# Three small edits to a decoder layer: the low gate product in two column tiles, a table load issued by another engine, and the first keys doubled by shuffles

## The chip, the cores and the metric

The kernel runs on one core of a Trainium2 chip. The metric is the device time of one execution in microseconds. Fewer is better.

## What is computed

One decoder layer on 2048 tokens of width 256, all in float32: `x = x + attn(LN(x))`, `x = x + xattn(LN(x), ctx)`, `x = x + moe(LN(x))`. The first part is the one that most of the change touches:

```
q = silu(x @ Wq); k_raw = x @ Wk; v = x @ Wv          # 16 heads of 16
z = cumlogsumexp([0, k_raw]); k = exp(k_raw - z[1:]); g = z[:-1] - z[1:]
q, k = [q cos, q sin], [k cos, k sin]                  # each head doubled from 16 to 32 columns, angle by position
o = gated linear attention(q, k, v, g)                 # in chunks, with a carried state
gate = sigmoid(x @ Wg1 @ Wg2)                          # 256 -> 16 -> 256
o = o * gate; o = o * rsqrt(mean(o * o) + 1e-6) * norm_w; return o @ Wo
```

The second part is attention over 1601 context rows with 16 heads. The third scores each token against 16 experts, takes the best four, and adds the weighted outputs of their networks (256 to 1024 to 256, with GELU).

## The kernel before

The program is written instruction by instruction, with a queue for each engine and semaphores between them. It has three stages.

The first stage (up to 214 us in the profile) is the linear attention. It takes the tokens in four blocks of 512 (`NB`), transposed, so that features lie on partitions. In each block, TensorE makes keys, queries, values and the gate; ACT and VectorE make exponentials and running sums (`key_sums`, a scan along the tokens). The running sum over one block feeds the `divisors` of the queries, `inverse` on ACT turns these into reciprocals (a logarithm and an exponential), and `scaled_queries`, `doubled_queries` and `rotated_queries` on VectorE make the operand `qc`. The keys are exponentials `ek` of two tiles of 128 features. Each head must appear twice, so SP copies `ek` into `ekd` by 32 small DMAs for each block (`doubled_keys`), and POOL multiplies `ekd` by the table `rope` into `kf` (`rotated_keys`). Then four chunks of 128 tokens follow: `scores`, `masked`, `turned_keys`, `outer`, `values`, `new_state`, `gated`. The output product of a block (`output`) runs in the next block, between the gate and the first scores. Its weights are `a_wos`, the product of `a_wo` and the norm weights, made once on VectorE before the blocks.

The gate of a block is `gate_low` on TensorE (256 features to 16, two matmuls that accumulate in one PSUM tile; a float32 matmul appears as two instructions, or passes, in the trace), a copy to `g1` on ACT, and `gate_high` (16 rows to 256). TensorE's order is `variance`, `gate_low`, `gate_high`, then `output` of the block before, then `scores`.

Beside block 0, before the loop over blocks, the keys of the context are made for the second stage: `context_keys` on TensorE and ACT, `key_lengths` on TensorE (two column tiles of 32 columns), and `longest_key` on VectorE, four times each. POOL splits them into three bfloat16 parts (`key_parts`) between its other work, and SP stores the parts. TensorE starts the first queries only when the fourth `longest_key` is done (`k_lmax`).

The second stage is the attention over the context (to about 662 us). The third stage routes the tokens: each chosen pair of token and expert gets a place in a table `slot_rows` in DRAM. 52 indirect DMAs from POOL write the first tokens into it, 128 entries of 8 bytes each. The last tokens don't go that way: VectorE and ACT build one-hot matrices, and TensorE multiplies them (`s_prod`, 12 steps). SP loads the table back into `slots` (128 rows of 2056 bytes) when the scatters have landed, VectorE adds the sum of the products to it, and from then on POOL gathers the rows of each of 79 tiles (`gather`) while TensorE multiplies (`gathered`, `first`, `second`). Before the first of them TensorE runs `idle_products`, which use nothing and change nothing. SP's order before the load of `slots` is: weights of expert 0 into both buffers, then, when the list of tiles is known, for each of the first two tiles a conditional reload of both weight arrays.

Of the kernel before, what the change touches and what calls it, by code (L numbers as in the profile page):

```python
# [7 lines left out]
ALU = mybir.AluOpType  # L8
# [11 lines left out]
H = 16  # L20
# [58 lines left out]
def decoder_layer(nc, d):  # L79


    with ExitStack() as ctx:
# [72 lines left out]
        with ExitStack() as st, nc.Block() as block:  # L155
# [11 lines left out]
            a_wo = sba("a_wo", [P, KD, D])  # L167
            a_wg1 = sba("a_wg1", [P, KD, H])
            a_wg2 = sba("a_wg2", [H, D])
            a_nw = sba("a_nw", [P, KD])  # L170
# [10 lines left out]
            v_hd = sba("v_hd", [P, NC, H, 32])  # L181
            g1 = sba("g1", [H, BLK])
            gs = sba("gs", [P, KD, BLK])
# [27 lines left out]
            s_ek = sema("ek"); s_alp = sema("alp"); s_z0 = sema("z0"); s_zz = sema("zz"); s_kf = sema("kf")  # L211
            s_qps = sema("qps"); s_eq = sema("eq"); s_qs = sema("qs"); s_qd = sema("qd"); s_ekd = [sema("ekd_%d" % f) for f in range(FT)]; s_ald = sema("ald"); s_rq = sema("rq"); s_lq = sema("lq"); s_rr = sema("rr")
            s_qf = sema("qf")
# [24 lines left out]
            @block.sync  # L238
            def _(sp):
                def context(i, own):  # L240
                    sp.dma_start(ctx_t[:, :, own], d["ctx_t"][:, :, own]).then_inc(ld_cq[i], 16)

                sp.dma_start(x_wk[:], d["x_wk"]).then_inc(ld_ctx, 16)
                context(0, slice(0, KPART))
                sp.dma_start(const[:, 0:1, :], d["const"][:, 0:1, :]).then_inc(ld_x0, 16)
                sp.dma_start(x_t[:, :, 0:BLK], d["x_t"][:, :, 0:BLK]).then_inc(ld_x0, 16)
                sp.dma_start(x_bk[:], d["x_bk"]).then_inc(ld_ctx, 16)
                context(1, slice(KPART, KEYP))
                sp.dma_start(const[:, 1:6, :], d["const"][:, 1:6, :]).then_inc(ld_const, 16)
                sp.dma_start(a_wk[:], d["a_wk"]).then_inc(ld_wk, 16)  # L250
                for dst, name in ((a_wv, "a_wv"), (a_wg1, "a_wg1"), (a_wq, "a_wq"), (a_wg2, "a_wg2"), (a_wo, "a_wo"), (a_nw, "a_nw")):
                    sp.dma_start(dst[:], d[name]).then_inc(ld_aw, 16)
                sp.dma_start(rope[:, :], d["rope"]).then_inc(ld_rope, 16)
                sp.dma_start(x_t[:, :, BLK:N], d["x_t"][:, :, BLK:N]).then_inc(ld_rope, 16)
                for dst, name in ((x_wv, "x_wv"), (x_wo, "x_wo"), (x_wq, "x_wq"), (x_bq, "x_bq"), (x_bo, "x_bo")):
                    sp.dma_start(dst[:], d[name]).then_inc(ld_xw, 16)
                doubled_keys(sp, 0)
                sp.wait_ge(k_neg, 2)
                sp.dma_start(n_dram.rearrange("(p n) -> p n", p=P), minus[:]).then_inc(k_out, 16)
                for i in range(NB):  # L260
                    sp.wait_ge(kp1, i + 1)
# [12 lines left out]

            @block.gpsimd
            def _(pool):
                def rotated_keys(i):
                    for f in range(FT):
                        pool.wait_ge(s_ekd[f], 128 * (i + 1))
                        pool.tensor_tensor(kf[:, i % 2, f, :], ekd[:, f, :], rope[:, i * BLK:(i + 1) * BLK], ALU.mult).then_inc(s_kf, 1)  # L280
# [36 lines left out]
            def _(act):  # L317
# [24 lines left out]
                def exp_keys(i, t):  # L342
                    act.wait_ge(s_ngm, KD * i + t + 1)
                    if i > 0:
                        act.wait_ge(s_zz, KD * (i - 1) + t + 1)
                        act.wait_ge(s_ekd[2 * t], 128 * i)
                        act.wait_ge(s_ekd[2 * t + 1], 128 * i)
                    act.activation(ek[:, t, :], psum[:, k_bank(i, t), :], ACT.Exp, bias=ngm[:, t:t + 1]).then_inc(s_ek, 1)
# [23 lines left out]
                def gate_low(i):  # L372
                    act.wait_ge(s_h1, i + 1)
                    act.activation(g1[:], psum[0:H, 6, :], ACT.Copy).then_inc(s_g1, 1)

# [41 lines left out]
                for i in range(NB):  # L417
# [4 lines left out]
                    exp_queries(i, 1)  # L422
                    plain_values(i, 0)
                    inverse(i, 0)
                    plain_values(i, 1)
                    inverse(i, 1)
                    squares(i + 1)
# [17 lines left out]
            def _(dve):  # L445
# [35 lines left out]
                def carried_state(i):  # L481
                    if i > 0:
                        dve.wait_ge(s_st, (NC + 1) * i)
                    for e in range(2):
                        dve.stream_shuffle(alpd[:, :, e], alp[:], twice[e]).then_inc(s_ald, 1)
                    dve.wait_ge(s_ald, 2 * i + 2)
                    dve.tensor_tensor(st8[:, 0], st8[:, 0], alpd[:].rearrange("p t e -> p (t e)").unsqueeze(2).to_broadcast([P, FT, 64]),
# [63 lines left out]
                def longest_key(i):  # L551
                    dve.wait_ge(k_lps, i + 1)
                    dve.tensor_reduce(k_len4[:, i:i + 1], psum[0:HR, 0, 0:KPART], AX_X, ALU.max).then_inc(k_lmax, 1)

                dve.memset(ones[:], 1.0).then_inc(set_up, 1)
                dve.memset(eps_ln[:], LN_EPS).then_inc(set_up, 1)
# [13 lines left out]
                longest_key(2)  # L570
                dve.wait_ge(ld_aw, 16 * 6)
                for k in range(KD):
                    dve.tensor_scalar(a_wos[:, k, :], a_wo[:, k, :], a_nw[:, k:k + 1], None, ALU.mult).then_inc(s_wos, 1)
                dve.wait_ge(s_wos, 2 + KD)
                longest_key(3)
                dve.wait_ge(ld_const, 16)
                dve.wait_ge(ld_rope, 16 * 2)
                for i in range(NB):
                    more = i + 1 < NB
                    carried_sum(i)  # L580
                    for t in range(KD):
                        key_sums(i, t)
                    divisors(i, 0)
# [10 lines left out]
                    rotated_queries(i, 1)  # L594
                    normalised(i + 1)
                    if i > 0:
                        residual(i - 1)
# [11 lines left out]
            def _(pe):  # L609
# [31 lines left out]
                def gate_low(i):  # L641
                    pe.wait_ge(s_vpl, 2 * i + 1)
                    for k in range(KD):
                        mm = pe.matmul(psum[0:H, 6, :], a_wg1[:, k, :], xa[:, i % 2, k, :], start=k == 0, stop=k == KD - 1)
                    mm.then_inc(s_h1, 1)
# [13 lines left out]

                def output(i):  # L660
                    pe.wait_ge(s_on, i + 1)
                    for t in range(KD):
# [99 lines left out]
                key_lengths(2)  # L762
                context_keys(3)
                key_lengths(3)
                pe.wait_ge(ld_aw, 16 * 6)
                pe.wait_ge(k_lmax, NB)
                pe.wait_ge(s_wos, 2 + KD)
                pe.wait_ge(ld_rope, 16 * 2)
                for i in range(NB):
                    more = i + 1 < NB  # L770
                    if i > 0:
                        pe.wait_ge(s_am, 2 * NC * i)
                    else:
                        pe.wait_ge(s_ek, KD)
                    queries(i, 0)
                    queries(i, 1)
                    mean(i + 1)
# [10 lines left out]
                    if i > 0:  # L788
                        output(i - 1)
                    scores(i, 0)  # L790
                    for c in range(NC):
# [62 lines left out]
        with ExitStack() as st:  # L854
# [465 lines left out]
            def _(sp):  # L1320
# [48 lines left out]
                for a in range(2):  # L1369
# [4 lines left out]
                    load_w2(e, a, new)  # L1374
                sp.wait_ge(s_scat, 16 * ((NB - 1) * NC + SENT) * TOPK)
                sp.dma_start(slots[:], slot_rows.rearrange("(p t) c -> p (t c)", p=P)).then_inc(l_slots, 16)
                next_w1(0, 0)
# [8 lines left out]
            def _(pool):  # L1386
                prepare_pool(pool)
                pool.wait_ge(s_pad, 16)
                for j in range(NB):
# [11 lines left out]
                    for c in range(NC if j < NB - 1 else SENT):  # L1401
                        for k in range(TOPK):
                            pool.indirect_dma_start(out=slot_rows, out_offset=bass.IndirectOffsetOnAxis(ap=slot_i[:, c, k:k + 1].bitcast(U32), axis=0),  # L1403
                                                    in_=entry[:, c, k, :], in_offset=None).then_inc(s_scat, 16)
                pool.wait_ge(s_zout, 16)
                pool.wait_ge(s_yout, 16 * NB)
# [575 lines left out]
def layouts(i):  # L1982
# [12 lines left out]
    def paired(w):  # L1995
# [4 lines left out]
        "a_wq": interleaved(i["L0_attn_Wq"]), "a_wk": interleaved(i["L0_attn_Wk"]), "a_wv": rows(i["L0_attn_Wv"]),  # L2000
        "a_wo": rows(i["L0_attn_Wo"]), "a_wg1": rows(i["L0_attn_Wg1"]), "a_wg2": np.ascontiguousarray(i["L0_attn_Wg2"]),
        "a_nw": column(i["L0_attn_norm_w"]),
# [28 lines left out]
```

## Time and profile before

| | |
|---|---|
| three timed runs | 1284.91, 1288.37 and 1288.5 us, median 1288.37 |
| the profiled execution | 1285.62 us, of which 1283.8 are the span of its instructions |
| TensorE (PE) busy | 1239.3 us, 97% of the span |
| TensorE's weight loads (PEld) | 836.0 us, 65% |
| ScalarE (ACT) | 677.8 us, 53% |
| VectorE (DVE) | 424.2 us, 33% |
| GpSimd (POOL) | 362.6 us, 28% |
| mean granted clock of TensorE | 0.988 of full speed |

Busy shares are means over stages with different limits. POOL and SP also issue DMAs, and that time does not count as busy.

### The profile page before, as it was taken

How to read it: one execution, taken by the hardware profiler on the slowest of the kernel's cores; microseconds unless marked ns; L12 is line 12 of the kernel's file. 1: busy time of each engine (PE TensorE's matmuls, PEld its weight loads, DVE VectorE, ACT ScalarE, POOL GpSimd, SP SyncE). 2: the span in 40 equal slices, each digit the busy share in tenths (PEclk: the TensorE clock that was granted, in tenths of full speed). 3: DMA queues.
4: the chain of work that ended last, by engine and by line, in shares of the span. 5: the costliest groups of instructions: out<-in, count | busy, mean ns of one | idle time of the engine just before them, and what ended most of it. 6: DMA issues, size and time to landing. Idle time of an engine off the chain costs nothing.

```text
span 1283.8 us, 30123 instructions
## 1 busy us (share of the span) xinstructions
PE 1239.3 (97%) x10870; PEld 836.0 (65%) x10870; DVE 424.2 (33%) x868; ACT 677.8 (53%) x1242; POOL 362.6 (28%) x390
## 2 busy tenths in 40 slices
PE   8899999999999999999976999999999999999997
PEld 3556555433333333333334999999999999999997
DVE  2887885811323234323533111111111111111111
ACT  4443243599989989989952333332323333232332
POOL 0452230000002212130163243343434334343432
PEclk9999999999999999999987999999999999999999
DMA  6111113840001011000053736557224622526210
GB/s 238 53 37 47 43 50 61 185 82 15 27 14 47 14 27 47 14 14 18 18 213 108 268 112 202 175 152 233 64 37 111 221 33 37 165 36 228 33 33 4
DMA packets 51093, 112.79 MB, mean 88 GB/s; under 512 B 13058, under 2 KB 34514, under 8 KB 43842
## 3 DMA queue, kind: packets, MB, share of 16 engines
q1 hardware_dynamic: 33028, 88.64, 21.6%
q0 software_dynamic: 17984, 23.02, 9.2%
q8 instruction: 58, 0.95, 0.3%
q14 instruction: 23, 0.19, 0.1%
HBM read 202.01 MB, written 20.83 MB: 174 GB/s over the span
## 4 chain that ended last, share of the span: by engine, by line
PE 75%; DVE 2%; ACT 2%; issue 2%; DMA 1%; SPq 0%; POOLq 0%; DVEq 0%; ACTq 0%
PE psum L1926 22%; PE psum L1934 21%; PE psum L1810 14%; PE psum L1799 12%; ACT pr L1473 2%; PE psum L1917 1%; PE psum L1824 1%; DMA slots<-slot_rows 1%; PE psum L1107 1%; PE psum L1958 1%; PE psum L1947 0%; PE psum L1853 0%; PE psum L1844 0%; PE psum L1071 0%; PE psum L1086 0%
## 5 line engine op out<-in xcount | busy, mean ns | idle before, releaser
L1473 ACT ACTIVATE pr<-psum 128x1024 f32<-128x1024 f32 (+1 forms) x416 | 383.2, 1076 | 24.6 <-PE psum L1799 24.5
L1501 ACT ACTIVATE q_room<-psum,arena 128x128 f32<-128x128 f32 x632 | 180.7, 369 | 402.7 <-PE psum L1926 402.7
L1926 PEld LDWEIGHTS psum<-q_room,arena 128*128 128x128 f32 x2528 | 294.5, 192 | 5.7 <-issue 0.9
L1926 PE MATMUL psum<-q_room,arena 128*128 128x128 f32 x2528 | 295.2, 275 | 1.2 <-DVE q_room L1755 1.2
L1934 PE MATMUL psum<-arena,q_room 128*128 128x256 f32 x1264 | 285.7, 379 | 0.0
L1934 PEld LDWEIGHTS psum<-arena,q_room 128*128 128x128 f32 x1264 | 234.1, 190 | 28.6
L1810 PE MATMUL psum<-pr,v_pad 128*32 128x512 f32 (+1 forms) x1664 | 222.2, 602 | 2.4 <-ACT pr L1473 1.8
L1424 POOL DMA_INDIRECT out_dram<-q_room,idx x79 | 125.2, 1585 | 302.1 <-DVE q_room L1764 266.7
L1799 PE MATMUL psum<-q_room,arena 97*32 97x512 bf16 (+1 forms) x2448 | 165.0, 379 | 0.0
L1799 PEld LDWEIGHTS psum<-q_room,arena 97*32 97x32 bf16 (+1 forms) x2448 | 72.3, 96 | 120.1 <-issue 88.4
L1762 DVE TENSOR_TENSOR yb<-psum,arena 128x256 f32<-128x256 f32 x79 | 33.5, 425 | 251.9 <-PE psum L1934 251.9
L1755 DVE COPY q_room<-psum 128x256 f32<-128x256 f32 x79 | 33.6, 425 | 221.4 <-PE psum L1917 221.4
L1416 POOL DMA_INDIRECT q_room<-xn_rows,idx x79 | 79.1, 1001 | 61.1 <-POOL idx L1412 59.6
L1810 PEld LDWEIGHTS psum<-pr,v_pad 128*32 128x32 f32 (+1 forms) x1664 | 35.9, 108 | 79.6 <-ACT pr L1473 74.7
L1403 POOL DMA_INDIRECT slot_rows<-entry,slot_i x52 | 51.3, 987 | 103.8 <-DVE slot_i L1649 89.2
L1523 DVE COPY arena<-psum 128x512 f32<-128x512 f32 x16 | 11.1, 692 | 199.9 <-PE psum L1810 199.9
L1392 POOL DMA_DIRECT2D out_dram<-ctx_t x4 | 3.5, 865 | 249.6 <-DVE ctx_t L1566 244.8
L1412 POOL CAST idx<-slots 128x1 uint32 x79 | 58.5, 741 | 15.7 <-DVE slots L1750 15.6
L1799 PE MATMUL psum<-q_room,kk_room 97*32 97x512 bf16 (+1 forms) x816 | 54.6, 379 | 0.9 <-DVE v_pad L1024 0.6
L280 POOL TENSOR_TENSOR kf<-ekd,rope 128x512 f32<-128x512 f32 x16 | 21.9, 1368 | 115.3 <-DMA ekd<-ek 115.3
L1799 PEld LDWEIGHTS psum<-q_room,kk_room 97*32 97x32 bf16 (+1 forms) x816 | 23.2, 96 | 43.2 <-issue 30.8
L1530 DVE RECIPROCAL arena<-arena 128x512 f32<-128x512 f32 x15 | 50.3, 3354 | 0.5
(240 smaller groups left out, 1013.0 us busy)
## 6 DMA issues: line engine op xcount, KB each, us to landing
arena<-in_f_w_dram SPq DMA_DIRECT2D x81, 1028.0 KB
arena<-in_f_w_dram SPq DMA_DIRECT2D x81, 1024.0 KB
q_room<-q_parts SPq DMA_DIRECT2D x96, 64.0 KB
ekd<-ek SPq DMA_DIRECT2D x128, 32.0 KB, 1.9
arena<-k_parts SPq DMA_DIRECT2D x18, 200.1 KB, 8.8
q_parts<-arena SPq DMA_DIRECT2D x12, 256.0 KB, 4.6
k_parts<-kp SPq DMA_DIRECT2D x12, 208.0 KB, 2.3
out_dram<-ctx_t POOLq DMA_DIRECT2D x4, 512.0 KB, 3.3
```

What stands on the lines that cost most here:

```text
L1403: pool.indirect_dma_start(out=slot_rows, out_offset=bass.IndirectOffsetOnAxis(ap=slot_i[:, c, k:k + 1].bitcast(U32), axis=0), in_=entry[:, ...
L1412: pool.tensor_copy(idx[:, a:a + 1], slots[:, bass.ds(at, 1)]).then_inc(s_idx, 1)
L1416: pool.indirect_dma_start(out=xg[:, a % 4], out_offset=None, in_=xn_rows, in_offset=bass.IndirectOffsetOnAxis(ap=idx[:, a:a + 1], axis=0)) ...
L1424: pool.indirect_dma_start(out=y_rows, out_offset=bass.IndirectOffsetOnAxis(ap=idx[:, a:a + 1], axis=0), in_=yt[:, a % 2], in_offset=None, ...
L1473: act.activation(pr[0:rows, step % 3, 2 * e:2 * e + 2, :], psum[0:rows, b:b + 2, :], ACT.Exp).then_inc(s_ex, 1)
L1501: act.activation(hid[:, a, f, :], psum[:, 2 * a + b, (f % 4) * P:(f % 4 + 1) * P], ACT.Gelu, bias=w1[:, a, KD * F + f:KD * F + f + 1]).the ...
L1530: dve.reciprocal(rden, rden).then_inc(s_rd, 1)
L1755: dve.tensor_copy(xgt[:, a], psum[:, 6 + a, 0:D].rearrange("p (k t) -> p k t", k=KD)).then_inc(s_xgt, 1)
L1799: mm = pe.matmul(psum[r:r + part, 2 * (p % 3) + j, :], key_rows(h)[0:SHIFT + 1, kt * P + r:kt * P + r + part], q_op[0:SHIFT + 1, h, :], st ...
L1810: mm = pe.matmul(psum[32 * j:32 * j + 32, 6, :], v_pad[0:rows, kt, 4 * g + j, :], pr[0:rows, (GR * i + n) % 3, j, :], start=kt == 0, stop= ...
L1926: mm = pe.matmul(psum[:, 2 * a + b, (f % 4) * P:(f % 4 + 1) * P], w1[:, a, k * F + f * P:k * F + (f + 1) * P], xgt[:, a, k, :], start=k == ...
L1934: mm = pe.matmul(psum[:, 4 + a, 0:D], hid[:, a, f, :], w2[:, a, f, :], start=f == 0, stop=f == FF - 1)
```

## The change

Five edits are made.

`gate_low` writes the products of the two halves of the input (128 features each) into two column tiles, PSUM partitions 0 to 31 and 32 to 63, and no longer adds them. The weights are padded from 16 to 32 columns with zeros. `g1` has 64 rows, and `gate_high` multiplies them by the second weights, which stand there twice (padded to 32 rows each), so that this product adds the halves.

The load of `slots` is issued by POOL, after its scatters, and no longer by SP.

For block 0, the keys are doubled by four shuffles on VectorE (`shuffled_keys`, counted by `s_dbl`) and no longer by SP's DMAs. The other blocks keep the DMAs.

The order around block 0 is another: its queries come before the fourth `key_lengths` on TensorE, the fourth `longest_key` stands between the two scans of block 0 on VectorE, and on ACT both `inverse` come before both `plain_values`.

`a_wos` is made behind `normalised(1)` in block 0 (`scaled_outputs`), and the waits for it and for `k_lmax` move to where they are needed.

```
-            a_wg1 = sba("a_wg1", [P, KD, H])
-            a_wg2 = sba("a_wg2", [H, D])
+            a_wg1 = sba("a_wg1", [P, KD, 32])
+            a_wg2 = sba("a_wg2", [HR, D])
...
-            g1 = sba("g1", [H, BLK])
+            g1 = sba("g1", [HR, BLK])
...
-                doubled_keys(sp, 0)
                 sp.wait_ge(k_neg, 2)
...
-                        pool.wait_ge(s_ekd[f], 128 * (i + 1))
+                        if i == 0:
+                            pool.wait_ge(s_dbl, f + 1)
+                        else:
+                            pool.wait_ge(s_ekd[f], 128 * i)
...
-                    act.activation(g1[:], psum[0:H, 6, :], ACT.Copy).then_inc(s_g1, 1)
+                    act.activation(g1[:], psum[0:HR, 6, :], ACT.Copy).then_inc(s_g1, 1)
...
-                    plain_values(i, 0)
-                    inverse(i, 0)
-                    plain_values(i, 1)
-                    inverse(i, 1)
+                    if i == 0:
+                        inverse(i, 0)
+                        inverse(i, 1)
+                        plain_values(i, 0)
+                        plain_values(i, 1)
+                    else:
+                        plain_values(i, 0)
+                        inverse(i, 0)
+                        plain_values(i, 1)
+                        inverse(i, 1)
...
+                def shuffled_keys(t):
+                    dve.wait_ge(s_ek, t + 1)
+                    for e in range(2):
+                        dve.stream_shuffle(ekd[:, 2 * t + e, :], ek[:, t, :], twice[e]).then_inc(s_dbl, 1)
+
+                def scaled_outputs():
+                    dve.wait_ge(ld_aw, 16 * 6)
+                    for k in range(KD):
+                        dve.tensor_scalar(a_wos[:, k, :], a_wo[:, k, :], a_nw[:, k:k + 1], None, ALU.mult).then_inc(s_wos, 1)
...
-                dve.wait_ge(ld_aw, 16 * 6)
-                for k in range(KD):
-                    dve.tensor_scalar(a_wos[:, k, :], a_wo[:, k, :], a_nw[:, k:k + 1], None, ALU.mult).then_inc(s_wos, 1)
-                dve.wait_ge(s_wos, 2 + KD)
-                longest_key(3)
+                dve.wait_ge(s_wos, 2)
+                shuffled_keys(0)
+                shuffled_keys(1)
...
-                    for t in range(KD):
-                        key_sums(i, t)
+                    key_sums(i, 0)
+                    if i == 0:
+                        longest_key(3)
+                    key_sums(i, 1)
...
                     normalised(i + 1)
+                    if i == 0:
+                        scaled_outputs()
...
-                        mm = pe.matmul(psum[0:H, 6, :], a_wg1[:, k, :], xa[:, i % 2, k, :], start=k == 0, stop=k == KD - 1)
+                        mm = pe.matmul(psum[32 * k:32 * k + 32, 6, :], a_wg1[:, k, :], xa[:, i % 2, k, :], start=True, stop=True)
...
-                key_lengths(3)
                 pe.wait_ge(ld_aw, 16 * 6)
-                pe.wait_ge(k_lmax, NB)
-                pe.wait_ge(s_wos, 2 + KD)
+                pe.wait_ge(s_ek, KD)
+                queries(0, 0)
+                queries(0, 1)
+                key_lengths(3)
+                pe.wait_ge(s_wos, 2)
...
+                    if i == 0:
+                        pe.wait_ge(k_lmax, NB)
                     scores(i, 0)
...
-                sp.wait_ge(s_scat, 16 * ((NB - 1) * NC + SENT) * TOPK)
-                sp.dma_start(slots[:], slot_rows.rearrange("(p t) c -> p (t c)", p=P)).then_inc(l_slots, 16)
...
+                pool.wait_ge(s_scat, 16 * ((NB - 1) * NC + SENT) * TOPK)
+                pool.dma_start(slots[:], slot_rows.rearrange("(p t) c -> p (t c)", p=P)).then_inc(l_slots, 16)
```

## Rows read from the trace of the kernel before

**Rows 1.** Order of time, 660 to 712 us: start, duration, engine, line; idle time before.

```profile
680.13 0.96 POOL L1403 DMA_INDIRECT slot_rows<-entry,slot_i  x1 [0.31 <-issue]
...
683.64 6.31 PE L1958 MATMUL psum<-x_t 128*128 128x256 f32 x28
...
687.90 0.34 SPq L1346 DMA_DIRECT2D arena<-in_f_w_dram  x1
...
688.91 0.43 SPq L1376 DMA_DIRECT2D slots<-slot_rows  x1
695.87 0.69 DVE L1750 TENSOR_TENSOR slots<-slots,psum 128x512 f32<-128x512 f32 x1 [8.78 <-DMA slots<-slot_rows]
...
696.61 5.97 PE L1947 MATMUL psum<-ones 128*128 128x512 f32 x8 [6.66 <-DVE slots L1750]
...
697.73 1.01 POOL L1416 DMA_INDIRECT q_room<-xn_rows,idx  x1 [0.81 <-POOL idx L1412]
...
703.38 3.84 PE L1926 MATMUL psum<-q_room,arena 128*128 128x128 f32 x32 [0.59 <-DVE q_room L1755]
```

**Rows 2.** DMA issues, 675 to 700 us: size, median time to landing.

```profile
arena<-in_f_w_dram SPq DMA_DIRECT2D x2, 1028.0 KB
...
xn_rows<-ctx_t POOLq DMA_DIRECT2D x1, 512.0 KB, 3.2
slots<-slot_rows SPq DMA_DIRECT2D x1, 257.0 KB, 6.9
...
q_room<-xn_rows,idx POOLq DMA_INDIRECT x2, 2.9
```

**Rows 3.** DMA issues, 719 to 741 us, where weight loads are in flight.

```profile
q_room<-xn_rows,idx POOLq DMA_INDIRECT x3, 5.9
```

**Rows 4.** Order of time, block 0, up to 70 us.

```profile
30.99 0.89 PE L741 MATMUL psum<-xn,const 128*32 128x416 f32 x4 [1.20 <-ACT xn L404]
32.00 0.58 DVE L553 TENSOR_REDUCE k_len<-psum 64x1 f32<-64x416 f32 x1 [3.84 <-PE psum L741]
...
32.68 3.67 PE L631 MATMUL psum<-xa,a_wq 128*128 128x512 f32 x8 [0.81 <-issue]
...
36.04 0.66 DVE L494 SCALAR_TENSOR_TENSOR eq<-eq,zz 128x512 f32<-128x512 f32 x1
...
39.84 0.60 ACT L369 ACTIVATE v_pl<-psum 128x512 f32<-128x512 f32 x1 [2.85 <-PE psum L637]
...
41.65 0.69 DVE L500 TENSOR_TENSOR eq<-psum,eq 128x512 f32<-128x512 f32 x1 [2.19 <-ACT eq L363]
...
42.38 0.72 DVE L505 STREAM_SHUFFLE qc<-eq 128x512 f32<-128x512 f32 x1
...
46.25 1.89 PE L644 MATMUL psum<-xa,a_wg 128*16 128x512 f32 x4
...
48.66 1.26 POOL L280 TENSOR_TENSOR kf<-ekd,rope 128x512 f32<-128x512 f32 x1 [3.79 <-DMA ekd<-ek]
...
48.82 1.55 PE L651 MATMUL psum<-g,a_wg 16*128 16x512 f32 x3 [0.68 <-ACT g L374]
...
51.78 2.36 DVE L519 TENSOR_TENSOR am<-psum,const 128x1024 f32<-128x1024 f32 x2 [0.51 <-PE psum L681]
```

**Rows 5.** Order of time, block 1, VectorE and POOL side by side.

```profile
88.10 3.03 DVE L511 TENSOR_TENSOR qc<-qc,rope 128x512 f32<-128x512 f32 x2
...
88.51 2.08 POOL L299 TENSOR_TENSOR kk_room<-kk_room,kp 128x832 f32<-128x832 f32 x1
```

**Rows 6.** Busy time by stretch: chunks of blocks 0 and 1; last: clock, DMA share, GB/s.

```profile
50.20:72.70 22.50, 21.45 (x346) 16.11 (x344) 18.93 (x26) 6.93 (x11) 9.91 (x14) 1.00 0.20 56
...
94.40:115.70 21.30, 21.10 (x345) 15.91 (x344) 16.74 (x26) 3.86 (x7) 2.72 (x3) 1.00 0.23 63
```

**Rows 7.** Order of time, block 2: the output product of block 1.

```profile
133.78 5.40 PE L664 MATMUL psum<-og,a_wos 128*128 128x512 f32 x8
```

**Rows 8.** Busy time of that stretch, with the granted clock third from the end.

```profile
134.60:138.00 3.40, 3.40 (x5) 1.33 (x4) 2.73 (x2) 2.12 (x2) 0.96 (x1) 0.50 0.45 147
```

More of the change, by code:

```diff
@@ L211, in decoder_layer @@
             s_ek = sema("ek"); s_alp = sema("alp"); s_z0 = sema("z0"); s_zz = sema("zz"); s_kf = sema("kf")
-            s_qps = sema("qps"); s_eq = sema("eq"); s_qs = sema("qs"); s_qd = sema("qd"); s_ekd = [sema("ekd_%d" % f) for f in range(FT)]; s_ald = sema("ald"); s_rq = sema("rq"); s_lq = sema("lq"); s_rr = sema("rr")
+            s_qps = sema("qps"); s_eq = sema("eq"); s_qs = sema("qs"); s_qd = sema("qd"); s_ekd = [sema("ekd_%d" % f) for f in range(FT)]; s_dbl = sema("dbl"); s_rq = sema("rq"); s_lq = sema("lq"); s_rr = sema("rr")
             s_qf = sema("qf")
@@ L345, in exp_keys @@
                         act.wait_ge(s_zz, KD * (i - 1) + t + 1)
-                        act.wait_ge(s_ekd[2 * t], 128 * i)
-                        act.wait_ge(s_ekd[2 * t + 1], 128 * i)
+                        if i == 1:
+                            act.wait_ge(s_dbl, 2 * t + 2)
+                        else:
+                            act.wait_ge(s_ekd[2 * t], 128 * (i - 1))
+                            act.wait_ge(s_ekd[2 * t + 1], 128 * (i - 1))
                     act.activation(ek[:, t, :], psum[:, k_bank(i, t), :], ACT.Exp, bias=ngm[:, t:t + 1]).then_inc(s_ek, 1)
@@ L422, in _ @@
                     exp_queries(i, 1)
-                    plain_values(i, 0)
-                    inverse(i, 0)
-                    plain_values(i, 1)
-                    inverse(i, 1)
+                    if i == 0:
[3 more added lines that the diff above has]
+                        plain_values(i, 1)
+                    else:
+                        plain_values(i, 0)
+                        inverse(i, 0)
+                        plain_values(i, 1)
+                        inverse(i, 1)
                     squares(i + 1)
@@ L484, in carried_state @@
                     for e in range(2):
-                        dve.stream_shuffle(alpd[:, :, e], alp[:], twice[e]).then_inc(s_ald, 1)
-                    dve.wait_ge(s_ald, 2 * i + 2)
+                        dve.stream_shuffle(alpd[:, :, e], alp[:], twice[e]).then_inc(s_dbl, 1)
+                    dve.wait_ge(s_dbl, FT + 2 * i + 2)
                     dve.tensor_tensor(st8[:, 0], st8[:, 0], alpd[:].rearrange("p t e -> p (t e)").unsqueeze(2).to_broadcast([P, FT, 64]),
@@ L660, in output @@
                 def output(i):
+                    if i == 0:
+                        pe.wait_ge(s_wos, 2 + KD)
                     pe.wait_ge(s_on, i + 1)
@@ L763, in _ @@
                 context_keys(3)
+                pe.wait_ge(ld_aw, 16 * 6)
+                pe.wait_ge(s_ek, KD)
+                queries(0, 0)
+                queries(0, 1)
                 key_lengths(3)
-                pe.wait_ge(ld_aw, 16 * 6)
-                pe.wait_ge(k_lmax, NB)
-                pe.wait_ge(s_wos, 2 + KD)
+                pe.wait_ge(s_wos, 2)
                 pe.wait_ge(ld_rope, 16 * 2)
@@ L772, in _ @@
                         pe.wait_ge(s_am, 2 * NC * i)
[L773 to L776, printed above, removed]
+                        queries(i, 0)
+                        queries(i, 1)
                     mean(i + 1)
@@ L789, in _ @@
                         output(i - 1)
+                    if i == 0:
+                        pe.wait_ge(k_lmax, NB)
                     scores(i, 0)
@@ L2000, in layouts @@
         "a_wq": interleaved(i["L0_attn_Wq"]), "a_wk": interleaved(i["L0_attn_Wk"]), "a_wv": rows(i["L0_attn_Wv"]),
-        "a_wo": rows(i["L0_attn_Wo"]), "a_wg1": rows(i["L0_attn_Wg1"]), "a_wg2": np.ascontiguousarray(i["L0_attn_Wg2"]),
+        "a_wo": rows(i["L0_attn_Wo"]), "a_wg1": rows(np.pad(i["L0_attn_Wg1"], ((0, 0), (0, 32 - H)))), "a_wg2": np.tile(np.pad(i["L0_attn_Wg2"], ((0, 32 - H), (0, 0))), (KD, 1)),
         "a_nw": column(i["L0_attn_norm_w"]),
```

## The prediction

> **What bounds the kernel now.** I read the page's busy shares first (the table above): TensorE is busy for 97% of the span, so only time in which it stands still or has work taken away can shorten it. I then asked the order of time for the three places that the diff touches.
>
> The first is the seam between routing and the expert tiles [rows 1]. The products that sort the last tokens end at 683.64 + 6.31 = 689.95 us. VectorE adds their sum to `slots` only at 695.87, after 8.78 us idle, released by the load of `slots`. SP issued that load at 688.91, just behind a weight load at 687.90. One weight load is 1 MB, two go ahead of `slots`, and the 257 KB took 6.9 us to land [rows 2]. After the addition TensorE runs eight idle passes (5.97 us) and starts the first expert product at 703.38. Beyond it TensorE is busy without a break, so what is won here reaches the end.
>
> The second is the front [rows 4]. The queries start at 32.68, POOL multiplies the last of the four doubled keys at 48.66 (done 49.92), the high gate product starts at 48.82, and VectorE masks the first scores at 51.78. The masking therefore has two nearly equal reasons: removing only one of them would give nearly nothing. The third is the gate: the low product's four passes of 128x16 take 1.89 us and TensorE waits for its copy before the high product; this happens four times.
>
> **The table load.** The last scatter is issued at 680.13 + 0.96 = 681.1 [rows 1]. Its landing has no row; I take the 2.9 us of a gather from POOL's queue [rows 2], counted from the issue: 683.0. POOL, which has nothing else to do, then issues the load. Its price is unknown for this queue: 3.2 us is what POOL's direct store of 512 KB took, 6.9 what SP's load took behind the weights [rows 2]. So it lands between 686.3 and 690.0, and I take 687, nearer the first since no weight load is issued until 687.90. Behind the load in POOL's order stand only waits for old stores and the gathers, which need its data anyway; on SP only the next weight load stood behind it. The two waits of VectorE then change places: the products at 689.95 come last. The addition starts near 690.1, 5.8 us earlier.
>
> Behind it the interval shrinks as well. The first gather is issued 1.86 us after the addition starts (697.73 against 695.87) and lands 2.9 us later, so at 694.9; the old one landed at 700.6, but TensorE was then in its idle passes until 702.58. Eight passes of the same width took 3.67 us in the queries [rows 4] against 5.97 here; TensorE had stood still for 6.7 us before them. Now it stands still for 0.9 us, so I take 3.67: from 690.8 to 694.5. The gather comes last, 694.9, plus the 0.8 us from 702.58 to 703.38: the first expert product starts at 695.7, 7.7 us earlier. One cost stands against it: the gather now falls into the weight loads. Gathers beside such loads took 5.9 us instead of 2.9 [rows 3]. Most of the 2 MB is through by 692, so I charge 0.7 us: **the tail gives 7.0 us**, 4.7 if the gather pays in full.
>
> A rule speaks against this edit. The Trainium skill (Trainium Kernel Development and Optimization, Key Constraints) says that the queues of SP, ACT and POOL share the same 16 DMA engines, so that another issuing engine saves only its issue time. By that alone the load would gain 0.4 us; the trace has no comparison of the two queues at one time, but here the issue moves 5.9 us ahead and past 2 MB of weights.
>
> **The front.** Removed from SP are block 0's 32 key copies. In their place VectorE runs four shuffles of 0.72 us, 2.9 us, in the 3.84 us that it stood idle before 32.00 [rows 4]. POOL's four products can follow at once and end near 35 instead of 49.92; they cover nothing any more. The queries move into TensorE's idle time ahead of the last key lengths: the context keys end at 30.99 - 1.20 = 29.8, so the queries run to 33.5 and the lengths start there, 2.5 us later than now. VectorE's last key maximum now sits between the two scans and waits for them: 33.5 + 1.0 + 0.58 = 35.1. One scan more (half of the 3.46 us between 32.58 and 36.04 at most, so 1.2 to 1.7) and the first divisor starts at 36.3 to 36.8, 0.3 to 0.8 us *later* than now. Behind this stalled maximum stand the second scan and both divisors, and ACT waits for these.
>
> ACT wins by order. Today it waits for the values (39.84) before its inverses. Afterwards it starts the inverses when the first divisor is done, about 37.1, and the same six activations follow without a gap: 2.7 us earlier. The squares, the variance product and the low gate product move with it, from 46.25 to 43.5. The low product in two column tiles costs what the key lengths cost, 0.89 us for 416 columns, so 1.1 for 512: 0.79 less than 1.89. The high product keeps its passes, with 64 rows instead of 16, and starts at 48.82 - 2.7 - 0.8 = 45.3. If all followed, the first masking would come 3.5 us earlier.
>
> VectorE may not follow. Its first scaled query (41.65) stood idle 2.19 us for ACT, so at most that is won, less the late divisor: 1.9. From there it is busy without a gap until the rotated queries are done. And POOL, freed early, now runs its padding and key splitting exactly beside them. In block 1, where this happens already, two rotated queries took 3.03 us beside POOL's subtraction [rows 5] instead of 1.3 (twice the 0.66 of a product of that size in [rows 4]): 1.7 us. The scaled output weights, moved behind the normalisation, add up to 0.7. By this bound the masking is 0.5 us later than now. What POOL does early it no longer does beside the chunks: the chunk stretch is 22.5 us in block 0 against 21.3 in block 1 [rows 6], both windows being set from scores to the next queries; that gives 1.2 us. So block 0 is worth 0.7 to 4.7 us. I take 2.8, the middle.
>
> **The gate in blocks 1 to 3.** Three times 0.79 us, on TensorE's path, as the output product follows at once: **2.4 us** at most; if VectorE's normalisation decides instead, 1. Moving `scaled_outputs` costs nothing else: its reader is block 1's output product, 40 us later. ACT copies 64 rows instead of 16 at the same width, for nothing. SP's queue loses its 32 issues of block 0 and its key stores follow earlier. The gate weights' loads grow by padding (32 columns instead of 16, 64 rows instead of 16), long before the 46 us at which they are read. TensorE's waits for the last key maximum and the scaled weights move behind the queries and are met by then.
>
> **The sum** is 7.0 + 2.8 + 2.4 = 12.2 us. The profiled execution took 1285.62 us around its span of 1283.8, so it would become 1273.4. The median of before is 2.75 us above that execution; I keep the distance: 1276.2, rounded to **1276**.
>
> **The rivals.** *The half clock goes too.* In block 2 the granted clock was 0.50 from 134.6 to 138.0 [rows 8], and the eight output passes took 5.40 us [rows 7] instead of 3.67: 1.7 us. Ahead of it TensorE had waited for the gate's copy and run the 16-row product. With 64 rows and a shorter gate it may stay at 2.4 GHz rather than fall to 1.2. The Trainium skill (TensorE: Matmul & The Clock Gate, Part 1) says that activity releases the throttle; the trace agrees in that the clock fell behind a thin stretch, but block 1 has the same stretch and no fall. Two such stretches gone make 3.4 us: 1272.5. *VectorE eats the front.* Block 0 at 0.7 and the gate at 1: 8.7 us in all, 1279.7; the tail's gather in full makes it 1282. *The load is late:* if the scatter's landing, which no row shows, came at 688, the load would meet the weights and the addition start past 694; the tail would keep about 1.5 us, and with the poor front the time is 1285, no change. *Slower:* POOL builds the load's pieces itself. If it cut them at 8 bytes as in the scatters, whose 128 entries cost it 0.96 us, 257 such sets would be 247 us of issue and the kernel near 1515. It decides once the load takes more than 13 us. Against it: POOL's 512 KB store landed in 3.2 us, and both sides are whole rows.
>
> **How the numbers follow.** The forecast (1273 to 1279) has 0.58, the half clock gone too 0.17, VectorE eating the front 0.16, the late load 0.06, the 8-byte load 0.03. The range holds all but the last two and a little of the edges: 1270 to 1282. 0.3% (3.9 us) is what a measurement here can tell from no change; the first three cases lie beyond it, so faster has 0.91, same 0.05, slower 0.04 (with 0.01 for a wait that I have not seen).
>
> **What would show it.** Right: VectorE's addition to `slots` released by TensorE, not by a DMA, 0.1 us behind the last sorting product; the idle passes near 3.7 us and less than 1 us between them and the first transposes; the low gate product at 1.1 us; POOL's four key products done before 36; block 0's masking before 51. Wrong: rotated queries of 3 us and a masking near 51.5 in block 0; a gather of 5.9 us; the addition still waiting for `slots`; half-clock stretches in new places.

## The result

The changed kernel takes 1269.97 us (median of four runs, 1269.33 to 1270.9) against 1287.45 us for the kernel before in the same comparison. The ratio is 0.9863, with a 95% interval of 0.9847 to 0.9879: faster by 17.5 us. The forecast was 1276 with a range of 1270 to 1282, so the time lies just below the range. Timed again later, it took 1270.38 against 1288.55. The profiled execution took 1269.98 us around a span of 1268.2; from the profiled execution of before (1285.62) that is 15.6 us. Of the runs of the experiments below, one of the gate alone (4479.20 us) and one of the kernel before (1835.79 us) stood far off the rest; the ratios leave them out, the medians do not.

The order of time of the changed kernel at the seam, to be held against [rows 1]:

```profile
673.37 0.59 POOL L1431 DMA_DIRECT2D slots<-slot_rows  x1 [1.42 <-DMA slot_rows<-entry,slot_i]
...
674.85 6.31 PE L1985 MATMUL psum<-x_t 128*128 128x256 f32 x28
...
679.12 0.34 SPq L1373 DMA_DIRECT2D arena<-in_f_w_dram  x1
...
681.27 0.69 DVE L1777 TENSOR_TENSOR slots<-slots,psum 128x512 f32<-128x512 f32 x1 [2.97 <-PE psum L1985]
682.01 3.70 PE L1974 MATMUL psum<-ones 128*128 128x512 f32 x8 [0.85 <-DVE slots L1777]
...
683.12 1.02 POOL L1443 DMA_INDIRECT q_room<-xn_rows,idx  x1 [0.81 <-POOL idx L1439]
...
686.75 0.44 PE L1944 MATMUL psum<-const,q_room 128*128 128x128 f32 x2 [1.04 <-DMA q_room<-xn_rows,idx]
...
687.77 3.84 PE L1953 MATMUL psum<-q_room,arena 128*128 128x128 f32 x32 [0.58 <-DVE q_room L1782]
```

And its DMA issues from 665 to 690 us, with the size and the median time to landing, as in [rows 2]:

```profile
xn_rows<-ctx_t POOLq DMA_DIRECT2D x1, 512.0 KB, 3.3
slots<-slot_rows POOLq DMA_DIRECT2D x1, 257.0 KB, 2.9
```

VectorE's addition is now released by TensorE, 0.1 us behind the last sorting product (674.85 + 6.31 = 681.16). The load was done at 676.3, before the weight loads at 679.12. From the last sorting product to the first expert product it takes 6.6 us; before it took 13.4. The last row but one shows the new wait: TensorE stands still for 1.04 us until the first gather has landed, 3.6 us after its issue.

Block 0, to be held against [rows 4]:

```profile
29.06 5.88 POOL L282 TENSOR_TENSOR kf<-ekd,rope 128x512 f32<-128x512 f32 x4 [26.24 <-DVE ekd L569]
...
33.74 0.89 PE L766 MATMUL psum<-xn,const 128*32 128x416 f32 x4
...
34.68 0.58 DVE L564 TENSOR_REDUCE k_len<-psum 64x1 f32<-64x416 f32 x1 [0.81 <-PE psum L766]
...
36.38 1.26 DVE L505 SCALAR_TENSOR_TENSOR eq<-eq,zz 128x512 f32<-128x512 f32 x2
...
37.07 0.63 ACT L366 ACTIVATE eq<-eq 128x512 f32<-128x512 f32 x1 [2.63 <-DVE eq L505]
...
39.30 0.69 DVE L511 TENSOR_TENSOR eq<-psum,eq 128x512 f32<-128x512 f32 x1
...
43.55 1.05 PE L667 MATMUL psum<-xa,a_wg 128*32 128x512 f32 x4
...
44.07 1.76 POOL L301 TENSOR_TENSOR kk_room<-kk_room,kp 128x832 f32<-128x832 f32 x1
44.44 3.22 DVE L522 TENSOR_TENSOR qc<-qc,rope 128x512 f32<-128x512 f32 x2
...
45.29 1.98 PE L674 MATMUL psum<-g,a_wg 64*128 64x512 f32 x4 [0.69 <-ACT g L379]
...
47.58 2.79 DVE L469 TENSOR_TENSOR xa<-cent,rstd 128x1024 f32<-128x1024 f32 x1
...
50.82 2.34 DVE L530 TENSOR_TENSOR am<-psum,const 128x1024 f32<-128x1024 f32 x2
...
55.48 1.23 DVE L530 TENSOR_TENSOR am<-psum,const 128x1024 f32<-128x1024 f32 x1
```

POOL's key products follow one another and end at 34.9 instead of 49.92. The divisor starts at 36.38, ACT's inverse at 37.07, the low gate product at 43.55 with 1.05 us, the high one at 45.29. VectorE pays beside POOL: two rotated queries take 3.22 us and the normalisation 2.79, and the first masking starts at 50.82.

Behind the gates of blocks 2 and 3 the busy time of the engines, with the granted clock third from the end, as in [rows 8]:

```profile
129.00:137.00 8.00, 7.99 (x60) 4.34 (x61) 7.51 (x7) 3.35 (x4) 2.73 (x2) 1.00 0.25 82
171.00:179.00 8.00, 7.90 (x89) 4.98 (x92) 7.92 (x8) 3.40 (x4) 2.60 (x2) 1.00 0.26 84
```

The half-clock stretches that stood there before (134.6 to 138.0 and 179.0 to 182.4) are gone. TensorE's own marks split the 15.6 us between the two profiled executions:

| stretch | before | after | gained |
|---|---|---|---|
| up to block 1's queries | 72.72 | 69.43 | 3.3 |
| block 1 | 42.98 | 42.16 | 0.8 |
| block 2 | 44.69 | 42.24 | 2.4 |
| block 3, to the first query product of the attention over the context | 45.13 | 42.61 | 2.5 |
| from there to the end of the last sorting product | 484.43 | 484.72 | -0.3 |
| from there to the first expert product | 13.43 | 6.61 | 6.8 |

Blocks 2 and 3 gain three times what block 1 gains. The excess, 1.6 to 1.7 us each, is a half-clock stretch that is no longer there; block 1 had none in this execution of before.

### The profile page after: what moved, and what is told of

It reads as the page before. It is cut to its first block, busy times and chain, and to the rows that moved or that the text cites. A ratio compares the mean times of both kernels' runs of the same rounds, so it can differ in the third digit from the quotient of the medians.

```text
span 1268.2 us, 30099 instructions
## 1 busy us (share of the span) xinstructions
PE 1231.9 (97%) x10870; PEld 834.0 (66%) x10870; DVE 428.3 (34%) x876; ACT 677.4 (53%) x1242; POOL 363.1 (29%) x391
## 4 chain that ended last, share of the span: by engine, by line
PE 76%; DVE 2%; ACT 2%; issue 2%; DMA 0%; POOLq 0%; DVEq 0%; ACTq 0%; POOL 0%
PE psum L1953 22%; PE psum L1961 21%; PE psum L1837 14%; PE psum L1826 13%; ACT pr L1500 2%; PE psum L1944 1%; PE psum L1985 1%; PE psum L1851 1%; PE psum L1134 1%; PE psum L1880 0%; PE psum L1871 0%; PE psum L1098 0%; DMA q_room<-xn_rows,idx 0%; PE psum L1113 0%; DVE v_pad L1051 0%
## 5 line engine op out<-in xcount | busy, mean ns | idle before, releaser
L1789 DVE TENSOR_TENSOR yb<-psum,arena 128x256 f32<-128x256 f32 x79 | 33.6, 425 | 251.9 <-PE psum L1961 251.9
L1782 DVE COPY q_room<-psum 128x256 f32<-128x256 f32 x79 | 33.6, 425 | 220.4 <-PE psum L1944 220.4
```

Source lines behind the costliest of these rows:

```text
L1782: dve.tensor_copy(xgt[:, a], psum[:, 6 + a, 0:D].rearrange("p (k t) -> p k t", k=KD)).then_inc(s_xgt, 1)
```

## The experiments

Eleven other kernels were timed, and the changed one again. Each number below is the median beside that of the kernel before in the same comparison, and the ratio with its 95% interval. The ratio is formed from the runs and not from the two medians, so the two can differ by up to 1.4 us.

**The gate alone.** The kernel before with the gate's part of the diff and nothing else.

```
-                        mm = pe.matmul(psum[0:H, 6, :], a_wg1[:, k, :], xa[:, i % 2, k, :], start=k == 0, stop=k == KD - 1)
+                        mm = pe.matmul(psum[32 * k:32 * k + 32, 6, :], a_wg1[:, k, :], xa[:, i % 2, k, :], start=True, stop=True)
...
-            g1 = sba("g1", [H, BLK])
+            g1 = sba("g1", [HR, BLK])
```

> The kernel before with the gate part alone (low product in two column tiles, high product over 64 rows). If the low gate product's own time is all that counts, each of the four blocks gains 0.79 us, 3.2 us in all, and half-clock stretches of 3.4 us after the gate stay as frequent as before. If the wider high product also keeps the clock, the profile shows no half-clock stretch before 600 us, and the median falls by 3.2 us plus 1.7 us for each stretch that a run of before has: 5 to 7 us.

1280.99 against 1288.29 us, 0.9947 (0.9931 to 0.9962): 7.3 us, or 7.9 by the median of the five runs near one another (1280.42). That is more than the 3.2 us of the passes, as the second theory said, and a little more than its 5 to 7. In its profile one half-clock stretch is left before 600 us, from 43.4 to 46.8, ahead of the first gate. That there would be none held for the blocks 1 to 3 only: in block 0 TensorE had stood still for 2.81 us, and the stretch falls on the variance product (3.44 us instead of 1.98), not on anything behind the gate.

**The wider gate without fewer passes.** The low product keeps its four passes in one tile and is padded to 64 columns, the high one to 64 rows.

```
-            a_wg1 = sba("a_wg1", [P, KD, H])
-            a_wg2 = sba("a_wg2", [H, D])
+            a_wg1 = sba("a_wg1", [P, KD, HR])
+            a_wg2 = sba("a_wg2", [HR, D])
...
-                        mm = pe.matmul(psum[0:H, 6, :], a_wg1[:, k, :], xa[:, i % 2, k, :], start=k == 0, stop=k == KD - 1)
+                        mm = pe.matmul(psum[0:HR, 6, :], a_wg1[:, k, :], xa[:, i % 2, k, :], start=k == 0, stop=k == KD - 1)
```

> The kernel before, with the low gate product still accumulating in one tile (padded to 64 columns) and the high product over 64 rows, 48 of them zero. No pass is saved. If the rows of the high product keep the clock, the half-clock stretches behind the gates of blocks 1 to 3 are gone as in the kernel with the gate part alone, and the median falls by 4 us, to 1284. If it is the shorter low product that keeps it, they stay and the median is 1288.

1284.60 against 1288.48 us, 0.9970 (0.9960 to 0.9981): 3.9 us for an edit that adds zeros and saves no pass. The median of the mean granted clocks of its runs is 0.990, against 0.986 for those of before. Order of time of its block 2, the gate and the output product:

```profile
131.04 1.93 PE L644 MATMUL psum<-xa,a_wg 128*64 128x512 f32 x4
133.65 1.98 PE L651 MATMUL psum<-g,a_wg 64*128 64x512 f32 x4 [0.68 <-ACT g L374]
135.56 3.70 PE L664 MATMUL psum<-og,a_wos 128*128 128x512 f32 x8
```

The output product takes 3.70 us, not the 5.40 of [rows 7]. The expectation spoke of the rows of the high product, but the edit also widens the low product from 16 to 64 columns. So what keeps the clock is the wider gate; whether its rows or its columns do was not separated.

**The table load alone, by POOL and by SP.** In the first kernel POOL issues the load as in the change. In the second SP still issues it, but sooner:

```
+                sp.wait_ge(s_scat, 16 * ((NB - 1) * NC + SENT) * TOPK)
+                sp.dma_start(slots[:], slot_rows.rearrange("(p t) c -> p (t c)", p=P)).then_inc(l_slots, 16)
                 sp.wait_ge(s_etile, 17)
                 for a in range(2):
...
-                sp.wait_ge(s_scat, 16 * ((NB - 1) * NC + SENT) * TOPK)
-                sp.dma_start(slots[:], slot_rows.rearrange("(p t) c -> p (t c)", p=P)).then_inc(l_slots, 16)
                 next_w1(0, 0)
```

> The kernel before with the load of slots issued by POOL alone. If the prediction's tail is right, the time from the last sorting product to the first expert product falls from 13.4 to 6.6 us, and the median by 6.8 us, whatever the front does; half-clock stretches in the linear attention stay as before. If the gather pays for the weight loads beside it in full, the gain is 4 to 5 us.

> The kernel before with the load of slots still issued by SP, but ahead of SP's wait for the list of tiles and the reloads of the weights. If what counts is the place in the order, this gains what POOL's load alone gained, 4.8 us: 1283.5. If POOL's own queue counts, it gains less than 1 us.

POOL: 1283.53 against 1288.29 us, 0.9968 (0.9955 to 0.9981), 4.8 us. SP: 1282.90 against 1288.48 us, 0.9946 (0.9927 to 0.9964), 5.6 us. The ratios make it 4.1 and 7.0 us, with intervals that just overlap. So POOL's queue has no advantage that shows, and the place in the order gives the gain: with SP's early load, too, VectorE's addition is released by TensorE, 0.11 us behind the last sorting product. The median of the first moved by less than the 6.8 us, although its seam gained them. Its order of time there, and the busy time of the stretch:

```profile
692.85 3.70 PE L1947 MATMUL psum<-ones 128*128 128x512 f32 x8 [0.85 <-DVE slots L1750]
...
698.72 5.47 PE L1926 MATMUL psum<-q_room,arena 128*128 128x128 f32 x32 [0.59 <-DVE q_room L1755]
```

```profile
699.50:702.90 3.40, 3.40 (x19) 3.40 (x18) 0.00 (x0) 1.06 (x4) 2.12 (x3) 0.50 0.27 77
```

From the last sorting product (692.0) to the first expert product it is 6.7 us, as forecast. But the granted clock is 0.50 over 3.4 us of that first product, which takes 5.47 us instead of 3.84: 1.6 us are given back. Before, a half-clock stretch (694.4 to 701.2) fell on the wait and the idle passes, which took 5.97 us instead of 3.70. They ended at 702.6 and the gather had landed at 700.6, so some 1.9 us of the seam were half-clock time. The 6.8 us hold that gain, and here most of it goes back one product later. In the changed kernel's profile no such stretch followed; in that of its second timing one stands from 688.0 to 691.4, and the first expert product takes 5.47 us there too.

**The front alone, and its two halves.** The new order of block 0 with the shuffles, then each of them without the other. The shuffles' part on the kernel before:

```
-                doubled_keys(sp, 0)
...
                 dve.wait_ge(s_wos, 2 + KD)
+                shuffled_keys(0)
+                shuffled_keys(1)
                 longest_key(3)
```

> The new order of block 0 and the shuffles alone, with the gate and the table load of before. Forecast from the changed kernel's profile: block 1's queries start at 69.4 plus 0.8 for the gate, 70.2, against 72.7: 2.5 us gained. If the gain of block 0 needs the gate as well, less than 1.5 us. If the half-clock stretches hang on the 16-row high product, one or two of them stand in the profile after the gate.

> The kernel before with the shuffles alone, the order of block 0 unchanged. If the masking of block 0 has two nearly equal reasons, it still starts near 51.6, and only the chunks gain, 1 us at most: the median falls by 0 to 1.2 us. If SP's copies alone bounded block 0, it falls by 3 us.

> The kernel before with the new order of block 0 alone; keys doubled by SP, gate and table load as before. If the two reasons for the first masking are nearly equal, the order alone gains nothing that can be measured (under 1 us), the shuffles alone 1.6 us, and both together 4.3 us. If the parts simply add, the order alone gains 2.7 us: 1285.8.

Both: 1284.00 against 1288.29 us, 0.9965 (0.9952 to 0.9977), 4.3 us. The shuffles alone: 1286.85 against 1288.48, 0.9990 (0.9978 to 1.0001). The order alone: 1287.35 against 1288.15, 0.9994 (0.9985 to 1.0004). Neither half is told from nothing. Together they gain more than the 2.4 us of the two medians added, but the intervals, 1.2 to 1.6 us to either side, don't exclude a plain sum. The profiles say more. With the order alone TensorE waits 2.36 us for POOL's last key product, and the first masking starts at 52.41: the keys were one reason. With the shuffles alone the keys are done before 35, and yet the masking starts at 55.65 and not near 51.6 as expected: two half-clock stretches stand in that block 0 (33.6 to 37.0 and 47.3 to 50.7), the queries take 5.37 us instead of 3.67, and the high gate product starts at 52.68. So the other reason holds the masking there, but this profile doesn't show how late it would be without them. In the profile of the front alone, block 1's queries start at 70.03, and all four gates are followed by a half-clock stretch, at 47.8, 88.7, 133.1 and 177.5.

**The changed kernel without its gate, and without its shuffles.**

```
+                doubled_keys(sp, 0)
                 sp.wait_ge(k_neg, 2)
...
-                        if i == 0:
-                            pool.wait_ge(s_dbl, f + 1)
-                        else:
-                            pool.wait_ge(s_ekd[f], 128 * i)
+                        pool.wait_ge(s_ekd[f], 128 * (i + 1))
```

> The changed kernel with the gate of before. If the gate is worth its 0.79 us a block only, this kernel is 3.2 us slower than the changed one, 1273.2 us. If the gate also keeps the clock, half-clock stretches come back and it is 5 to 7 us slower, 1275 to 1277 us.

> The changed kernel with block 0's keys doubled by SP's DMAs again. The last key product of POOL then ends near 50.5 and the first masking starts near 51.8 instead of 50.8, and POOL's key splitting meets the chunks: 1 us and 1.2 us, so 1272. If the shuffles gave nothing because VectorE bounds block 0, it is no slower than the changed kernel, 1270.

Without the gate: 1278.05 against 1288.29 us, 0.9919 (0.9902 to 0.9935), so 7.7 us slower than the changed kernel's 1270.38, above both expectations; half-clock stretches are back at 48.4, 89.4, 133.7 and 178.1. Without the shuffles: 1275.23 against 1288.48, 0.9895 (0.9879 to 0.9911), 4.9 us slower, where I had expected 2. Order of time in that kernel:

```profile
48.96 1.26 POOL L280 TENSOR_TENSOR kf<-ekd,rope 128x512 f32<-128x512 f32 x1 [3.80 <-DMA ekd<-ek]
...
50.48 2.01 PE L699 MATMUL psum<-qc,kf 32*128 32x128 f32 x32 [3.19 <-POOL kf L280]
52.53 2.36 DVE L525 TENSOR_TENSOR am<-psum,const 128x1024 f32<-128x1024 f32 x2 [4.26 <-PE psum L699]
```

The rest of the block is ready and TensorE waits 3.19 us for the last key product. The granted clock is 0.50 from 50.6 to 54.0, and the second masking starts at 59.36 instead of 55.48. From there to block 1's queries it is 13.95 us in both kernels. So in the profile the late key costs 3.9 us, all ahead of the second masking: its wait, the half-clock stretch, and POOL's splitting, which now stands beside the first chunk. What each is worth was not told apart.

**Does VectorE's late masking cost anything?** Two attempts at a faster kernel, with the changed kernel timed beside them.

```
                     if i == 0:
+                        scaled_outputs()
                         longest_key(3)
...
                     pool.wait_ge(kk_in, KD * i + KD)
+                    if i == 0:
+                        pool.wait_ge(s_xn, 2)
```

> The changed kernel again, on the chip of the two that follow. If its half-clock stretches are gone for good and not by the luck of one profile, all its runs lie within 2 us around 1270 with a mean granted clock of 0.993 or more.

> The changed kernel with the scaled output weights made ahead of VectorE's fourth key maximum, where it waits 0.8 us, instead of behind the normalisation. If VectorE bounds the first masking, that comes 0.6 us earlier and the median is 1269.4; if TensorE does, nothing changes.

> The same, and POOL's key splitting of block 0 waits for the normalisation of block 1's input. If POOL's work beside VectorE is what costs (rotated queries 3.2 us instead of 1.3, normalisation 2.8 instead of 1.2), the first masking comes near 48.5, and of the 2.3 us some 1.2 go back in the chunks: the median is 1268. If the contention only moves into the chunks, it is no faster than the kernel with the weights moved alone.

The changed kernel: 1270.38 us (1269.41 to 1271.11). The weights early: 1270.59 (1270.20 to 1270.66). With the key splitting late as well: 1269.94 (1269.59 to 1271.29). All are against 1288.55 us, and the three ratios, 0.9857, 0.9860 and 0.9860, differ by less than their intervals of 0.0016 to either side. Neither beats the changed kernel, and the 1268 expected of the last one did not come. With the weights early the first masking starts 20.7 us behind the first queries, with the changed kernel 20.6: moving the weights gained nothing. One run of the changed kernel had a mean granted clock of 0.992, a little under the 0.993 expected of all. Order of time in the last one:

```profile
44.56 1.26 DVE L524 TENSOR_TENSOR qc<-qc,rope 128x512 f32<-128x512 f32 x2
46.49 1.23 DVE L471 TENSOR_TENSOR xa<-cent,rstd 128x1024 f32<-128x1024 f32 x1 [0.67 <-ACT rstd L332]
...
48.43 2.36 DVE L532 TENSOR_TENSOR am<-psum,const 128x1024 f32<-128x1024 f32 x2 [0.71 <-PE psum L707]
...
54.52 2.36 DVE L532 TENSOR_TENSOR am<-psum,const 128x1024 f32<-128x1024 f32 x2
```

Without POOL beside them, the rotated queries take 1.26 us instead of 3.22 and the normalisation 1.23 instead of 2.79, and the first masking comes 2.4 us earlier. The second one comes 1.0 us earlier only, and this kernel's queries had started 0.5 us earlier (29.75 against 30.21): in the changed kernel the chunk after the late masking is short (4.66 us from masking to masking against 6.09 here). The contention is real and mostly absorbed there. What is left does not show in the medians.

## Why the prediction was off, point by point

**Two steps failed, and both left out the clock.** The first is the term "The gate in blocks 1 to 3. Three times 0.79 us", called 2.4 us at most. Between the two profiled executions these blocks gained 5.8 us: the 2.4 us of the passes, and 3.3 us for the two half-clock stretches behind the gates of blocks 2 and 3, which went too. The other terms were near: 6.8 us for the forecast 7.0 at the tail, 3.3 for 2.8 in the front, 0.3 lost in between. So the sum came to 15.6 and not 12.2.

The second is the last line of the sum: "The median of before is 2.75 us above that execution; I keep the distance". The distance goes with the clock. Of the 64 runs of before near one another in the later comparisons, the eight with a mean granted clock of 0.988 took 1285.5 us on average, the 23 with 0.986 took 1288.6, the three with 0.983 took 1290.9. The profiled execution has 0.988 and half-clock stretches behind 2 of its 3 gates of blocks 1 to 3. No usual run of before has a trace of its own, but in seven profiles with the gate of before (this one among them) such a stretch stands behind 18 of the 21 gates. In seven profiles with the wide gate, it stands behind none of 21. The changed kernel had nothing to keep the distance with: its clock is 0.992 to 0.994, its eight runs lie within 1.8 us, and the profiled execution of the first four stands at their median. The 3.4 us that the sum lacks and the 2.8 of the distance are the 6.2 us between 1276.2 and 1270.0.

**The rival "the half clock goes too" was the case, and I gave it 0.17.** Its price of 1.7 us a stretch was right: block 1 takes 42.98 us in before without a stretch, and 44.69 with one in the profile of the table load alone. What spoke against it was that block 1 "has the same stretch and no fall"; in five of the other six profiles with that gate block 1 has the fall, so its absence was the chance of one execution. The rival was counted twice only, from that same execution. With three behind the gates of a usual run it is 5.1 us, and the same sum of 12.2 us from 1288.3 gives 1271. The kernel with only the gate widened shows it by itself, 3.9 us, and the gate alone gives 7.3 instead of 3.2.

**Two small slips.** The middle of 0.7 and 4.7 us is 2.7, not 2.8, and two stretches of 1.7 us taken from 1276.2 leave 1272.8, not 1272.5. Neither changes anything.

**The tail was right.** 7.0 us were forecast and 6.8 measured between the two profiles. The load landed at 676.3, 2.9 us after its issue; the idle passes took 3.70 for the forecast 3.67; the gather took 3.6 us, which is 2.9 and the 0.7 charged. The gain belongs to the order: SP's early load gained as much as POOL's. By the Trainium skill (Trainium Kernel Development and Optimization, Key Constraints), another issuing queue saves only issue time; the two runs agree in that POOL's queue gained no more than SP's (4.8 and 5.6 us). What I missed is that the next half-clock stretch can fall on the first expert product, 1.6 us in five of the eight profiles with an early load.

**The front.** 2.8 us were forecast for block 0, 3.3 measured, but split otherwise. The two nearly equal reasons are borne out as far as the runs go: each half alone is not told from nothing, and with the order alone TensorE waits for the keys. Right were the late divisor (36.38 against 36.04) and the contention: 3.22 us for two rotated queries against the 3.03 taken from block 1. The lower bound, a masking 0.5 us later, was too dark: it came 1.0 us earlier, where the middle that I took stands for 1.6. POOL's work leaving the chunks was priced at 1.2 us, and the first chunk gave more: from the first masking to the second it is 4.66 us instead of 7.22. Before, in order of time:

```profile
56.70 1.76 POOL L303 TENSOR_TENSOR kp<-kk_room,kp 128x832 bf16<-128x832 f32 x1
57.00 1.74 DVE L530 TENSOR_TENSOR st<-st,st_d 128x256 f32<-128x256 f32 x1
...
59.00 2.34 DVE L519 TENSOR_TENSOR am<-psum,const 128x1024 f32<-128x1024 f32 x2
```

The product of 1.74 us takes 0.42 in the changed kernel, where POOL is done by then. The rest of the 2.56 us was not followed step by step. From the second masking on the change loses 0.2 us. So the number for the front is near partly by luck: one part came out lower and the other higher.

**The gate's passes.** 1.05 us for the forecast 1.1, and 0.8 us a block. *VectorE eats the front*, *the load is late* and *slower* did not happen.

**Open.** Which part of the gate's product keeps the clock, its rows or its columns, was not told apart, nor why the changed kernel's seam is followed by a half-clock stretch in one profile and not in another. The parts alone give 4.3 + 7.3 + 4.8 = 16.4 us, the whole 18.2 in the same kind of comparison. The 1.8 us lie within the intervals of the parts. They would also fit a half-clock stretch in block 0: nine of the other kernels have one there in their profiles, between 33 and 56 us, and neither the changed kernel nor its two variants with VectorE's or POOL's work moved have one; why is open.

## What to carry to other kernels

Before a sum is made against the profiled execution, ask why the other runs stand off it: a mean granted clock beside each time tells whether the distance is half-clock time, and an edit that touches TensorE's thin products may remove or move it. A load that a later stage waits for belongs ahead of bulk loads in the issue order; which engine issues it is second. And of two nearly equal reasons for one wait, test each alone and both, and read the wait itself in the traces: the medians of the halves could not be told from nothing, while the trace of the one showed TensorE waiting 2.36 us for the key.

## What the runs showed of the hardware

Zeros added to the gate's two thin products, 48 columns to the low one and 48 rows to the high one, made the kernel 3.9 us faster with no pass saved. In the seven profiles in which the high product has 64 rows the granted clock stayed at 2.4 GHz behind the gates of blocks 1 to 3 in 21 of 21 cases; in seven with 16 rows it fell to 1.2 GHz in 18 of 21. In the Trainium skill (TensorE: Matmul & The Clock Gate, Part 1) it is activity that releases the throttle; here TensorE waited 0.7 us between the two gate products and ran them in the same time in both kernels (1.89 and 1.98 us before, 1.93 and 1.98 padded), and the width of the products made the difference. Two VectorE products of 128x512 took 1.26 us alone and 3.22 beside POOL's key splitting. The four shuffles were not slowed beside POOL's key products (0.71 to 0.74 us each, 0.72 in [rows 4]), but the scan behind them was (2.25 us, and 1.27 for the second one, when POOL was done).
